# Order of work in the first layer: mixed inputs, projections, key and value parts

## The diff under test

In the first layer, the first mixed input is completed on VectorE and the other four on GpSimd ahead of its two weight subtractions. K0 moves behind the decay's first product and K1 behind the bonus product. The receptance is projected in two channel halves, one ahead of the first four spreads and one between them and the last four; the gate projection follows, and the bonus product after it. VectorE takes receptance times key after the first scans, and bonus and gate after the first reads. K5, V4 and V5 move later, the last behind the next layer's norm. The feed-forward key comes ahead of its receptance, with its square on VectorE. GpSimd's subtractions 4 to 7 come later. The constant -0.5 is set on the chip, and some loads change places.

```diff
-FILL = {'maa': ['K0'], 'mix': ['K1'], 'y': ['K2', 'V0'], 'var': ['K3'], 'rs': ['V1'], 'wo': ['K4', 'V2', 'K5'], 'f': ['V3'],
-        'kk': ['V4'], 'fv': ['K6', 'V5', 'K7'], 'b': ['V6', 'V7']}
+FILL = {'mix': ['K0'], 'g': ['K1'], 'y': ['K2'], 'y1': ['V0'], 'var': ['K3'], 'rs': ['V1'], 'wo': ['K4', 'V2'], 'f': ['V3'],
+        'fv': ['K5', 'V4', 'K6'], 'b': ['V5', 'K7', 'V6', 'V7']}
...
-    p = norm("a") + turn("s", "maa") + fill('maa') + turn("v", *[f"mix{f}" for f in MIX_ORDER]) + fill('mix')
-    p += turn("s", "dec1", "k", "dec2", "v", "r") + turn("v", *[f"vb{n}" for n in range(4)], "bonus", *[f"vb{n}" for n in range(4, S0)])
-    p += turn("v", "g", "y0") + fill('y') + turn("v", "y1", "var") + fill('var') + turn("v", "rs") + fill('rs')
-    p += tokens("wo") + fill('wo') + norm("f") + fill('f') + turn("s", "rr", "kk") + fill('kk') + tokens("fv") + fill('fv')
+    p = norm("a") + turn("s", "maa") + turn("v", *[f"mix{f}" for f in MIX_ORDER]) + turn("s", "dec1") + fill('mix')
+    p += turn("s", "dec2", "k", "v", "r0") + turn("v", *[f"vb{n}" for n in range(4)]) + turn("s", "r1")
+    p += turn("v", *[f"vb{n}" for n in range(4, S0)], "g", "bonus") + fill('g') + turn("v", "y0") + fill('y')
+    p += fill('y1') + turn("v", "y1", "var") + fill('var') + turn("v", "rs") + fill('rs')
+    p += tokens("wo") + fill('wo') + norm("f") + fill('f') + turn("v", "kk") + turn("s", "rr") + tokens("fv") + fill('fv')
...
+            load(sp, ident[:, :], 'ident', "ident_in")
             load(sp, cols[:, :], 'cols', "cols_in")
-            load(sp, ident[:, :], 'ident', "ident_in")
             load(sp, ctxT[:, :, :], 'ctxT', "ctx_in")
             load(sp, maa_w1, 'maa_w1', "maa_in")
             load(sp, maa_w2a, 'maa_w2a', "maa_in")
             load(sp, maa_w2b, 'maa_w2b', "maa_in")
             load(sp, consts[:, :], 'consts', "consts_in")
             load(sp, v_rows_f32, 'v_rows', "v_rows_in")
-            sp_slice(sp, 0)
-            sp_slice(sp, 1)
             load(sp, dec_w1, 'dec_w1', "dec_in")
             load(sp, dec_w2, 'dec_w2', "dec_in")
+            sp_slice(sp, 0)
             sp.dma_start(z_a[:, 0:4 * EC * E], d['w0'][:, 0:4 * EC * E]).then_inc(S("w0_in"), 16)
+            sp_slice(sp, 1)
...
-            pe_fill(pe, 'maa')
...
-            pe_fill(pe, 'mix')
...
+            pe_fill(pe, 'mix')
+            pe.wait_ge(*turns.emptied("dec1"))
+            pe_channels(pe, turns.open(pe, "dec2"), lambda k, e: dec_w2[:, e * P:(e + 1) * P], lambda k: d1[:, :], kc=1)
             pe.wait_ge(S("w0_in"), 16)
             project("k", 0, W0.index('Wk'))
-            pe.wait_ge(*turns.emptied("dec1"))
-            pe_channels(pe, turns.open(pe, "dec2"), lambda k, e: dec_w2[:, e * P:(e + 1) * P], lambda k: d1[:, :], kc=1)
             project("v", 2, W0.index('Wv'))
-            project("r", 3, W0.index('Wr'))
+
+            def receptance(e):
+                bank = turns.open(pe, f"r{e}")
+                mix_ready(3)
+                for k in range(EC):
+                    m = pe.matmul(bank[:, 0:T], w0[:, W0.index('Wr'), k, e * P:(e + 1) * P], mixed(3)[:, k, :], start=(k == 0),
+                                  stop=(k == EC - 1))
+                turns.close(m)
 
             def spread(n):
                 e, d0 = divmod(2 * n, S0)
...
                     m = pe.matmul(bank[:, c * T:(c + 1) * T], spread_v[:, d0 + c, :], rkvw["v"][:, e, :], start=True, stop=True)
                 turns.close(m)
 
-            def read_out(e):
-
+            def read_begin(e):
+                bank = turns.open(pe, f"y{e}")
                 pe.wait_ge(*turns.emptied("bonus"))
-                bank = turns.open(pe, f"y{e}")
                 pe.matmul(bank[:, 0:T], centre[:, S0, :], bv[:, e, :], start=True, stop=False)
-                for n in range(S0):
+                return bank
+
+            def read_pairs(e, bank, pairs):
+
+                for n in [2 * i + j for i in pairs for j in range(2)]:
                     pe.wait_ge(S("read"), S0 // 2 * e + n // 2 + 1)
                     m = pe.matmul(bank[:, 0:T], centre[:, n, :], st[:, e, n, 0:T], start=False, stop=(n == S0 - 1))
-                turns.close(m)
-
+                return m
+
+            receptance(0)
             pe.wait_ge(S("spread_in"), 16)
             pe.wait_ge(*turns.emptied("v"))
             for n in range(S0 // 2):
                 spread(n)
+            receptance(1)
+            for n in range(S0 // 2, S0):
+                spread(n)
+            project("g", 4, W0.index('Wg'))
             pe.wait_ge(S("centre_in"), 16)
             pe.wait_ge(S("ruk"), EC)
             bank = turns.open(pe, "bonus")
             for e in range(EC):
                 m = pe.matmul(bank[:, e * T:(e + 1) * T], centre[:, S0 + 1, :], ruk[:, e, :], start=True, stop=True)
             turns.close(m)
-            for n in range(S0 // 2, S0):
-                spread(n)
-            project("g", 4, W0.index('Wg'))
-            read_out(0)
+            pe_fill(pe, 'g')
+            turns.close(read_pairs(0, read_begin(0), range(S0 // 2)))
+            pe_fill(pe, 'y')
             pe.wait_ge(S("ctx_hi"), 1)
             pe.wait_ge(S("ctx_lo"), 1)
-            pe_fill(pe, 'y')
-            read_out(1)
+            pe_fill(pe, 'y1')
+            turns.close(read_pairs(1, read_begin(1), range(S0 // 2)))
...
-            pe.wait_ge(S("xr_in"), EC)
-            pe_tokens(pe, "rr", lambda k: xr[:, k, :], lambda k: w0[:, W0.index('ffn_Wr'), k, :], EC)
             pe.wait_ge(S("xk_in"), EC)
             pe_channels(pe, turns.open(pe, "kk"), lambda k, e: w0[:, W0.index('ffn_Wk'), k, e * P:(e + 1) * P],
                         lambda k: xk[:, k, :])
-            pe_fill(pe, 'kk')
-            pe.wait_ge(S("kk_sq"), 1)
+            pe.wait_ge(S("xr_in"), EC)
+            pe_tokens(pe, "rr", lambda k: xr[:, k, :], lambda k: w0[:, W0.index('ffn_Wr'), k, :], EC)
+            pe.wait_ge(*turns.emptied("kk"))
             pe_block_out(pe, "fv", lambda k: kk[:, k, :], lambda k: w0[:, W0.index('ffn_Wv'), k, :], EC)
             pe_fill(pe, 'fv')
...
-            act_fill(s, 'maa')
-            act_split(s, 0)
-            act_split(s, 1)
-            act_fill(s, 'mix')
             bank = turns.wait_full(s, "dec1")
             turns.done(s.activation(d1, bank[0:DEC, 0:T], ACT.Tanh), "dec1")
-            bank = turns.wait_full(s, "k")
-            turns.done(s.activation(rkvw["k"], two(bank), ACT.Copy), "k")
+            act_fill(s, 'mix')
             bank = turns.wait_full(s, "dec2")
             for e in range(EC):
                 i = s.activation(rkvw["w"][:, e, :], bank[:, e * T:(e + 1) * T], ACT.Exp, bias=col('a_time_decay', e))
             turns.done(i, "dec2")
             s.wait_ge(*turns.emptied("dec2"))
             s.activation(rkvw["w"], rkvw["w"], ACT.Exp, scale=-1.0).then_inc(S("w_done"), 1)
-            for n in "vr":
+            for n in "kv":
                 bank = turns.wait_full(s, n)
                 turns.done(s.activation(rkvw[n], two(bank), ACT.Copy), n)
+            act_split(s, 0)
+            act_split(s, 1)
+            for e in range(EC):
+                bank = turns.wait_full(s, f"r{e}")
+                turns.done(s.activation(rkvw["r"][:, e, :], bank[:, 0:T], ACT.Copy), f"r{e}")
             bank = turns.wait_full(s, "g")
             s.activation(gate, two(bank), ACT.Tanh, scale=0.5).then_inc(S("gate_tanh"), 1)
             s.wait_ge(*turns.emptied("g"))
...
+            s.wait_ge(*turns.filled("bonus"))
...
+            act_fill(s, 'g')
             squared(0)
             s.activation(warm[:, :], ident[:, 0:1], ACT.Sqrt)
             act_fill(s, 'y')
+            act_fill(s, 'y1')
...
-            bank = turns.wait_full(s, "kk")
-            turns.done(s.activation(kk, two(bank), ACT.Relu), "kk")
-            s.wait_ge(*turns.emptied("kk"))
-            s.activation(kk, kk, ACT.Square).then_inc(S("kk_sq"), 1)
-            act_fill(s, 'kk')
             act_fill(s, 'fv')
...
+                if n == 0:
+                    v.wait_ge(*turns.emptied(f"mix{f}"))
+                    v.tensor_tensor(mixed(f), mixed(f), xs[:, :, 1:T + 1], ALU.add).then_inc(S("x5"), 1)
+
+            def receptance_key(e):
+                v.wait_ge(*turns.emptied(f"r{e}"))
...
-            bank = turns.wait_full(v, "bonus")
-            turns.done(v.tensor_tensor(bv, two(bank), rkvw["v"], ALU.mult), "bonus")
+            for e in range(EC):
+                receptance_key(e)
             for n in range(S0 // 2, S0):
                 outer(n)
             for i in range(S0 // 2):
...
                 read(0, i)
+            bank = turns.wait_full(v, "g")
+            v.wait_ge(S("gate_tanh"), 1)
+            turns.done(v.scalar_tensor_tensor(out=gate, in0=gate, scalar=1.0, in1=two(bank), op0=ALU.add, op1=ALU.mult), "g")
+            bank = turns.wait_full(v, "bonus")
+            turns.done(v.tensor_tensor(bv, two(bank), rkvw["v"], ALU.mult), "bonus")
```

(37 more changed lines are left out.)

## The computation

```python
xn = _ln(x, ln1_w, ln1_b)
sx = _token_shift(xn, state[:, i1])
xxx = jnp.tanh((xn + sx * maa_x) @ maa_w1).reshape(b, l, 5, 1, 32)
x5 = xn[:, :, None] + sx[:, :, None] * (maa_stack + jnp.matmul(xxx, maa_w2))
w = jnp.exp(-jnp.exp(time_decay + jnp.tanh(x5[:, :, 1] @ decay_w1) @ decay_w2))
r, k, v = x5[:, :, 3] @ Wr.T, x5[:, :, 0] @ Wk.T, x5[:, :, 2] @ Wv.T
g = jax.nn.silu(x5[:, :, 4] @ Wg.T)
# per token and head, from state s0:
#   a = k (outer) v; out = r . (faaaa * a + s); s = a + w * s
# group norm of out, then
x = x + att * g @ Wo.T
# second norm, token shift, xk and xr
rr, kk = jax.nn.sigmoid(xr @ ffn_Wr.T), jnp.square(jax.nn.relu(xk @ ffn_Wk.T))
x = x + rr * (kk @ ffn_Wv.T)
# layer 2: self and cross attention, MLP; layer 3: cross attention with
# kh = ctx @ wk, vh = ctx @ wv (wide: 16 heads of 128); layer 4: latent attention
```

## The kernel as it stood

| what | value |
|---|---|
| median of 3 runs | 422.77 us |
| the profiled execution: its time, its span | 422.58 us, 420.6 us |
| spans of the 8 cores | 419.1 to 420.6 us |
| mean granted TensorE clock | 0.992 (this core), 0.996 (the others) |
| busy over the span: TensorE, VectorE, ScalarE, GpSimd | 91%, 47%, 48%, 36% |
| TensorE busy in 10 to 20, 20 to 30, 30 to 40 us | 8.97, 9.60, 8.34 us |
| the same in 40 to 50, 50 to 60, 60 to 70, 70 to 80 us | 8.69, 9.17, 9.47, 9.83 us |
| granted clock in 40 to 50 us; in the other stretches from 0 to 100 us | 0.83; 1.00 |
| TensorE's wait for the first norm's rows, the longest | 7.0 us |
| TensorE's wait for the second norm's blend (line 833) | 0.7 us |

### Profiler output for the unedited kernel

The page is one execution under the profiler, slowest core; times in us unless marked ns, Lnnn a source line. Parts: engine busy times, 40 slices in busy tenths (PEclk is TensorE's granted clock), DMA queues, the critical chain, the costliest instruction groups (busy, mean ns, idle before and its releaser), DMA issues.

```text
span 420.6 us, 6851 instructions; the slowest of 8 cores (419.1 to 420.6 us)
## 1 busy us (share of the span) xinstructions
PE 381.7 (91%) x2484; PEld 317.6 (76%) x2484; DVE 196.7 (47%) x513; ACT 202.2 (48%) x494; POOL 149.9 (36%) x186
## 2 busy tenths in 40 slices
PE   2897999998899888998999999989999998997797
PEld 2575888977678676687878989767798987885476
DVE  3339944438731497312144665533455554026510
ACT  2230425428773287814155556524565651418743
POOL 3430113635224452212145757443476744000000
PEclk9999899999899999999999999999999999999999
DMA  7995513271011020039098000018000000000000
GB/s 176 310 334 184 153 51 124 67 211 51 29 49 51 19 83 2 1 123 327 2 307 293 0 2 1 2 57 268 0 3 0 2 0 2 0 2 0 2 2 12
DMA packets 9524, 34.72 MB, mean 83 GB/s; under 512 B 1074, under 2 KB 2452, under 8 KB 7444
## 3 DMA queue, kind: packets, MB, share of 16 engines
q1 hardware_dynamic: 9492, 34.29, 25.7%
HBM read 34.16 MB, written 0.13 MB: 82 GB/s over the span
## 4 chain that ended last, share of the span: by engine, by line
PE 73%; issue 10%; DVE 7%; POOL 5%; ACT 3%; DMA 1%; SPq 0%; DVEq 0%; POOLq 0%; ACTq 0%
PE ps L389 10%; PE ps L1415 7%; PE ps L1395 6%; PE ps L1424 6%; PE ps L1377 4%; PE ps L624 4%; PE ps L366 3%; PE ps L1406 3%; PE ps L609 2%; PE ps L710 2%; POOL w_lo L591 2%; PE ps L1383 2%; PE ps L458 2%; PE ps L1630 2%; ACT kv_zone L1861 2%
## 5 line engine op out<-in xcount | busy, mean ns | idle before, releaser
L1591 POOL TENSOR_TENSOR z_a<-z_a,z_w 128x512 f32<-128x512 f32 x32 | 33.1, 1039 | 50.2 <-DVE z_w L1527 49.1
L591 POOL TENSOR_TENSOR w_lo<-z_s,w_hi 128x512 fp32r<-128x512 f32 x24 | 30.7, 1282 | 49.6 <-DVE z_a L871 26.4
L1465 ACT ACTIVATE z_a<-ps,z_w 128x257 f32<-128x257 f32 x64 | 29.8, 472 | 20.4 <-DVE z_w L1519 20.4
L1415 PE MATMUL ps<-z_a,kv_zone 128*128 128x256 f32 x128 | 34.6, 392 | 1.8 <-DVE w_lo L1539 1.6
L1474 ACT ACTIVATE z_a<-ps 128x512 f32<-128x512 f32 x32 | 19.1, 597 | 34.5 <-PE ps L1406 34.5
L1395 PE MATMUL ps<-kv_zone,z_w 128*128 128x257 f32 x128 | 33.2, 382 | 0.2
L1537 DVE TENSOR_SCALAR w_hi<-ps,cols 128x256 fp32r<-128x256 f32 x32 | 15.5, 484 | 35.1 <-PE ps L1424 34.5
L1415 PEld LDWEIGHTS ps<-z_a,kv_zone 128*128 128x128 f32 x128 | 21.8, 189 | 10.4 <-ACT z_a L1474 8.7
L1119 ACT ACTIVATE z_a<-z_a 128x256 f32<-128x256 f32 x64 | 28.3, 503 | 0.0
L1519 DVE TENSOR_REDUCE z_w<-ps 128x2 f32<-128x514 f32 x32 | 22.2, 694 | 12.0 <-PE ps L1395 12.0
L1424 PE MATMUL ps<-w_hi 128*128 128x256 f32 x64 | 23.9, 373 | 2.3 <-DVE w_lo L1539 2.3
(11 more groups left out here) (252 smaller groups left out, 935.4 us busy)
## 6 DMA issues: line engine op xcount, KB each, us to landing
z_s<-wkv_dram SPq DMA_DIRECT2D x32, 256.0 KB, 3.4
z_a<-w_dram SPq DMA_DIRECT2D x2, 1024.0 KB, 12.1
z_w<-w_dram SPq DMA_DIRECT2D x2, 1024.0 KB, 7.3
z_s<-wq_dram SPq DMA_DIRECT2D x1, 2048.0 KB, 9.4
z_a<-wo_dram SPq DMA_DIRECT2D x1, 2048.0 KB, 11.4
z_a<-wq_dram SPq DMA_DIRECT2D x1, 2048.0 KB, 9.8
z_w<-wo_dram SPq DMA_DIRECT2D x1, 2048.0 KB, 16.6
z_a<-fc_dram SPq DMA_DIRECT2D x2, 1024.0 KB, 19.9
```

The lines of the kernel that those rows point to most:

```text
L591: g.tensor_tensor(w_lo[:, c], src, w_hi[:, c].bitcast(F32), ALU.subtract).then_inc(S("kv_lo"), 1)
L1415: m = pe.matmul(ps[:, 6, 0:T], vh[a][:, kc, h * D2:(h + 1) * D2], prT[h % 2][:, kc, :], start=(kc == 0), stop=(kc == 1))
L1465: m = s.activation(pr[h % 2][:, q, :], ps[:, 2 * (h % 2) + q, 0:KEYS], ACT.Exp, bias=small["neg"][h % 2][:, q:q + 1], accum_out=small["sum ...
L1591: g.tensor_tensor(part, part, wide(small["inv"][h % 2], 2, [P, TC, T]), ALU.mult).then_inc(S("l2_norm"), 1)
```

## Expected

TensorE was taken to bound the kernel, so only its gaps count: minus 0.7, plus 0.5, plus 1.9, about plus 1.7 us, less a little for splits, gave 424.1 us, range 421.4 to 425.7.

## Measured

Run time went up by 1.7%.

The changed kernel takes 430.24 us (median of 4 runs; 422.86 us before, in the same comparison): the ratio is 1.0172, with a 95% interval of 1.0149 to 1.0195. It is slower by about 7.4 us, and the forecast was 424.1 us with a range from 421.4 to 425.7. In some of the comparisons one or two executions ran in a slower state, with a lower granted clock on one or both dies (479.61 us here, 472.76 before); the medians include them, the ratios do not.

What follows compares the result with a forecast made beforehand.

Steps and rivals of the forecast that it cites:

- The start of the spreads: Front of the first layer: the spreads, which began at 27.98 us, should begin about 4.1 us earlier.
- The read-out: First read-out: its bonus product, behind all four reads and the gate, comes at about 40.6 us; gain only 0.7 us.
- its slow clock: First read-out: its 5.41 us for 16 matmuls, usually 3.6, should stay.
- Behind the norms: Projections at the second norm wait 1.2 instead of 0.7 us, plus 0.5; four parts in one bank behind norm b, plus 1.9.
- The little that the forecast took off: Whole kernel: an unsized deduction from about plus 1.7 us, for splits no longer running beside VectorE's norms.
- The other side: Read-out at full clock saves 1.9 us, second read-out ends 3 us earlier: about 421.8 us; chance of over 0.2% faster 0.26.

## Review

### Why the prediction was wrong

The kernel is slower for three reasons, in the order of the program. First, TensorE runs part of the front at half rate on six of eight cores, which puts 5.1 us on the slowest core (spreads at 30.00 us, and at 24.91 on the same core with TensorE's early gaps filled). This is the main cause: it turns a gain of 3 us at the spreads (the products that copy v over the state rows) into a loss of 2. Second, the first read-out (TensorE's sum over those rows, which begins with VectorE's bonus product) waits longer and later, since VectorE computes the bonus product behind all its reads, and the stretch from the spreads to the end of the second read-out grows by 3.8 us. Third, TensorE waits more behind the second norm and the norm after it, 3.1 us. That the half rate is the clock is inferred from durations that double, since the granted clock reads 1.00 there.

The direction was right, and the waits at the read-out and behind the norms came as forecast; the size was off by a factor between five and six: 1.3 us more were forecast (424.1 us), and 7.4 more came (430.24 against 422.86).

**The start of the spreads, the step that failed.** It was to come 4.1 us earlier, since the first mixed input no longer waits for GpSimd, a key part leaves the path, half the receptance moves back and the norm no longer waits for the columns. On the best core it did: 24.83 us against 28.72. On the slowest it came at 30.00 against 27.98, 2.0 us later. The forecast priced TensorE's products at the full rate that they had shown before, and counted the earlier norm among the gains. The earlier norm did the opposite. Its rows came at 5.1 instead of 7.0 us, TensorE then waited for the context (0.63 us) and for VectorE (0.64), and behind the product of the mixing weights for the tanh (0.73), a wait that a key part had covered. On six of the eight cores it then ran part of the front at half rate, on core 2 from 11 to about 24 us: there the stretch from the product of the mixing weights to the end of the key part took 13.5 us, and 8.6 on core 0 of the same execution. With four products that nobody reads put into those gaps and nothing else changed, all cores reached the spreads by 26.1 us, core 2 at 24.91, and the time fell from 1.0172 to 1.0097 of before, 3.2 us; with the norm merely made to wait for the columns again, as before, it fell to 1.0115, 2.4 us.

The Trainium skill, "TensorE: Matmul & The Clock Gate", Part 1 on the clock gate, says that the throttled state is the default and activity releases it, and that the cold stretch differs from run to run. The traces agree, with the cores of one execution in the place of runs: the product of the mixing weights took 2.1 us on four cores and 3.9 on the other four, and with the gaps filled the slow stretch was over by 13 us on all of them.

**The read-out.** Its new wait for the bonus product was forecast at 3.4 us more from the spreads on, and was 3.4 (the gap itself 3.21 us, with 3.5 forecast); its slow clock was forecast to stay, and stayed. The forecast left out that the bonus product on TensorE now stands behind the wait too, and this stretch grew by another 0.4 us. What it did not ask is how much this one wait costs in all. With gate and bonus computed ahead of VectorE's reads the wait fell from 3.21 to 0.80 us, the granted clock of the stretch rose from 0.50 to 1.00, and the time fell to 1.0065 of before, 4.5 us less.

**Behind the norms.** Forecast 0.5 + 1.9 us, measured 3.1. The gaps came as forecast: 1.30 us ahead of the feed-forward key, then 1.29, 0.69 and 0.69 us, because each of four filling parts (slices of the third layer's keys and values) in one bank waits for ScalarE to empty it. Missing was that TensorE's first six products after a wait took 0.97 us instead of 0.71, at each of the two waits that are new. With two of the four parts back ahead of the norm the stretch from Wo to the attention layer took 27.3 us instead of 29.8 on every core. The little that the forecast took off for splits beside VectorE's norms did not show: the waits account for the whole 3.1 us.

**The other side.** The way to a faster kernel was taken to be the read-out at full clock, ending the second read-out 3 us earlier; by the forecast's own terms, 0.7 and 1.9, it is 2.6. With the wait in place no core of the changed kernel had the full clock there. And it would have been worth little. In the kernel before, cores 0 and 5 took 3.73 us for the sum over the rows behind the same wait of 2.29 us for which the other six took 5.41. Their spans, 420.3 and 420.1 us, were no shorter: both ran 110 to 120 us at a granted clock of 0.83 and took 333.9 and 334.0 us from the attention layer on, where five others took 332.2 to 332.5.

**The sum.** On core 2 against the kernel before: 3.1 us gained in front by the new order (24.91 against 27.98 us, with the gaps filled), 5.1 lost by the half rate, 3.8 at the read-outs, 3.1 behind the norms, 1.3 gained later: 7.6 us, as the span. The 1.3 us is a slow stretch in the attention layer that fell on this core before and not after. With the first two losses undone the kernel took 422.76 us (ratio 1.0014), and with all three a ratio of 0.9969. So the losses found cover the whole difference. With all three undone the cores reached the attention layer about 2 to 3.5 us earlier than before, at 83.7 to 85.6 against 86.2 to 87.6 us, and little of it shows in the time: the granted clock fell inside the attention layer (0.69 from 110 to 120 us on the slowest core). What brings that on was not tried.

### What to carry to other kernels

A product's duration read from a trace holds for the work around it: before pulling work forward at the start of a kernel, see what TensorE does in the gaps that this opens, and compare all cores, not the slowest alone. A wait on TensorE can cost more than its length: behind the 3.21 us at the read-out all eight cores had slow products, behind 0.80 us none. So the product that ends the wait should be computed as early as its inputs allow. Small parts set as filling behind a norm in one bank each wait for their forerunner's eviction (0.69 to 1.29 us here); setting two of them elsewhere took 2.5 us off the stage, and banks of their own were not tried.

### What the runs showed of the hardware

- Starting earlier made the kernel slower: with TensorE's first product put back from 5.1 to 5.7 us to 7.2 to 8.2 us, and fewer gaps behind it, the kernel took 2.4 us less.
- Half rate in the first 24 us does not show in the granted clock of the rows (1.00 while products took 3.79 instead of 2.00 us); later it does (0.50 in 48 to 50 us).
- The full rate, once there, did not last in front: cores 5 and 6 of the changed kernel took 2.00 us for the twenty products at 13.5 us, and up to 1.94 instead of 1.05 us for the decay's first four at 16.5, behind gaps of 0.73 and 0.87 us.
- Cores that run one program on the same sort of data differed by 5.2 us at 30 us, and which ones were slow changed from one kernel to the next.
- From the attention layer to the end of the span every core of all eight traces took 332.1 to 332.6, 333.6 to 334.1 or 336.7 to 336.9 us. In the kernel before, the three cores of the middle group had a granted clock of 0.83 from 110 to 120 us and the five of the first group 1.00; with all three causes undone, the two cores of the last group had 0.69 and 0.72 there.
- With all three causes undone, and every core at the attention layer within 2 us, the kernel still ended in two groups of times, some 2.5 us apart.
